# Experts' second layer: four block products of full depth become seven of half depth

## The edit

The stage expup now also uses seven block products: it splits its depth of 512 into two halves of 256, its output and tokens in two as before, and each product is two chunks of 128 deep (24 matmuls instead of 48). Its activation blocks are the four half blocks of the scaled experts' values; their four sums (S1 to S4, 128x1024 each) go into the freed buffer `we` and are made beside its own products. Its four weight sums are made beside the last two products of the stage exp. The splits of its weights for products 1, 2 and 3 run two or three products ahead. All seven products are added to the result, two adds of 128x1024 each, and both adds of a product stand ahead of the next weights' split or sums in VectorE's queue. The loads of x pairs 4 to 7 and of two weight blocks for the second half are issued at later events. The weights of the stage are laid out anew in DRAM, in the same two loads of 1 MB.

```diff
@@ products @@
-PRODUCTS = [(s, i) for s in range(NSTAGE) for i in range(4 if STAGES[s][1] == "expup" else 7)]
+PRODUCTS = [(s, i) for s in range(NSTAGE) for i in range(7)]
...
+def chunks_in(n):
+    return 2 if kind_of(n) == "expup" else 4
...
+S_PLACE, S_AFTER = {}, {}
+T_ID, T_LAST, T_WHEN = {}, [], {}
+_turn, _users = 0, {}
...
+    if kind_of(_n) == "expup":
+        S_PLACE[_n] = ((_turn + _i // 2) % 2, _i % 2)
+        _halves = [S_PLACE[_n]]
...
+        _last = T_LAST[_id - 4] if _id >= 4 else (-2, 0)
+        _beside = _n - {1: 2, 2: 3, 3: 2}.get(_i, 1) if kind_of(_n) == "expup" else _n - 1
+        T_WHEN[_n, _j] = (_beside, 0 if _last[0] < _beside else _last[1] // 2 + 1)
...
+def s_split_beside(n):
+
+    if kind_of(n) == "exp" and PRODUCTS[n][1] == 6:
+        return [n + 1, n + 2]
+    if n == LAST or kind_of(n + 1) == "up0" and PRODUCTS[n][1] == 6 or kind_of(n) == "expup" and PRODUCTS[n][1] == 0:
         return []
-    found = []
-    for j in range(groups_in(n) // 2):
-        before = T_LAST[T_ID[n, j] - 4] if T_ID[n, j] >= 4 else (-2, 0)
-        if when == (0 if before[0] < n - 1 else before[1] // 2 + 1):
-            found.append(j)
-    return found
+    return [n + 1]
...
@@ beside which product the weight sums run @@
-                  4: [(s, "T4", 0), (s, "T4", 1), (s, "T4", 2)]}.get(i, [])
+                  4: [(s, "T4", 0), (s, "T4", 1), (s, "T4", 2)],
+                  5: [(s + 1, "T1", 0), (s + 1, "T2", 0)], 6: [(s + 1, "T3", 0), (s + 1, "T4", 0)]}.get(i, [])
...
@@ views and sources @@
+        up_w11, up_w21, up_w12, up_w22 = (w[:, b, j * 8 * P:(j + 1) * 8 * P] for b in (3, 1) for j in range(2))
+        up_t1, up_t2 = we[:, 2, :], we[:, 3, :]
...
+                return [e_block(b) for b in range(4)]
...
-                return w_half((3, 3, 1, 1)[i], j)
+                return (up_w11, up_w21, up_t2, up_t1, up_w22, up_w12, up_w21)[i]
...
+            return (we[:, 0, :], we[:, 1, :]) if STAGES[s][1] == "expup" else (st[:, 0, :], st[:, 1, :])
...
@@ loads @@
-                        sp.wait_ge(t_ready, t_at(FIRST[s - 1] + (0 if block == "22" else 2), 1))
+                        sp.wait_ge(t_ready, t_at(FIRST[s - 1] + (6 if block == "22" else 5), 0))
...
-                    last = ("exp", 5) if c < 2 else ("exp", 4) if c < 4 else ("expup", 0) if c < 6 else ("expup", 1)
-                    sp.wait_ge(s_ready, S_ID[phase_of(h - 1, *last)] + 1)
+                    last = ("exp", 5) if c < 2 else ("exp", 4) if c < 4 else ("expup", 5 if c < 6 else 6)
+                    sp.wait_ge(s_ready, phase_of(h - 1, *last) + 1)
...
+                    load_x(h + 1, 4)
+                    load_x(h + 1, 5)
+                    load_w(s + 1, "12")
+                    load_x(h + 1, 6)
+                    load_x(h + 1, 7)
                     load_w(s + 1, "22")
...
@@ TensorE @@
-                at, slot = (g % 2 * 4 + p) * P, T_ID[n, g // 2] % 4
+                at, slot = ((g * 2 if kind_of(n) == "expup" else g % 2 * 4) + p) * P, T_ID[n, t_half_of(n, g)] % 4
                 w_hi, w_lo = t_hi[:, slot, at:at + P], t_lo[:, slot, at:at + P]
-                slot = S_ID[n] % 2
-                x_hi, x_lo = s_hi[:, slot, p * TN:(p + 1) * TN], s_lo[:, slot, p * TN:(p + 1) * TN]
+                slot, cols = s_place(n)
+                cols = slice(cols.start + p * TN, cols.start + (p + 1) * TN)
+                x_hi, x_lo = s_hi[:, slot, cols], s_lo[:, slot, cols]
...
-                if kind == "expup":
-                    if i == 0:
-                        wait_taken(pe, phase_of(h, "exp", 5 if g < 2 else 6), 4 + g % 2)
-                    elif i == 1:
-                        wait_taken(pe, phase_of(h, "exp", 6), g)
-                    else:
-                        wait_taken(pe, n - 2, g)
+                if kind == "expup" and i == 0:
+                    wait_taken(pe, phase_of(h, "exp", 5 if g < 2 else 6), 4 + g % 2)
...
-                    fresh = g >= 4 or kind == "expup" or i in (0, 1, 5)
+                    fresh = g >= 4 or i in (0, 1, 5)
                     begun = lora and g >= 2
-                    for p in range(4):
-                        last = product(n, g, p, fresh and p == 0 and not begun, p == 3)
+                    for p in range(chunks_in(n)):
+                        last = product(n, g, p, fresh and p == 0 and not begun, p == chunks_in(n) - 1)
...
@@ VectorE: weight sums @@
+                if name == "T1" and kind == "expup":
+                    e = phase_of(h, "exp", 0)
+                    dve.wait_ge(*loaded["11"])
+                    dve.wait_ge(*loaded["12"])
+                    dve.wait_ge(t_made, TMADE_AT[s - 1, "T4", 2])
+                    dve.wait_ge(t_ready, t_at(e + 2, 2))
+                    out, left, right = up_t1, w12, w11
...
@@ VectorE: order beside each product of the stage @@
+                    for beside in s_split_beside(n):
+                        s_split(beside)
+                    if i in (3, 4):
+                        t_split(n, 0)
+                    if i == 0:
+                        s_sum(s, "S1")
+                        s_sum(s, "S2")
+                    take(dve_own(n)[0])
+                    take(dve_own(n)[1])
+                    if i not in (3, 4):
+                        t_split(n, 0)
+                    if i == 2:
+                        s_sum(s, "S4")
+                    if i == 3:
+                        s_sum(s, "S3")
+                    for what in t_sums_beside(n):
+                        t_sum(*what)
+                    if i == 6 and h + 1 < HALVES:
+                        s_split(n + 1)
+                    continue
```

More of the change, by code:

```diff
@@ L47 @@
 ENDS = (1, 4, 6, 5)
-UP_TO_BLOCK = (0, 2, 3, 1)
 E_BANK = (6, 4, 6, 4, 6, 0, 2)
@@ L80, in groups_of, with t_half_of @@
     return range(2 * j, 2 * j + 2)
-S_ID, S_LAST = {}, []
-T_ID, T_LAST = {}, []
+S_PLACE, S_AFTER = {}, {}
+T_ID, T_LAST, T_WHEN = {}, [], {}
+_turn, _users = 0, {}
 for _n, (_s, _i) in enumerate(PRODUCTS):
-    _up = kind_of(_n) == "expup"
-    if _up and _i >= 2:
-        S_ID[_n] = S_ID[_n - (1 if _i == 2 else 3)]
-    else:
[L92 to L97, removed]
-        else:
[L99 to L105, removed]
-def t_halves(n, when):
-    if kind_of(n) == "expup" and PRODUCTS[n][1] % 2 == 1:
-        return []
-    found = []
-    for j in range(groups_in(n) // 2):
-        before = T_LAST[T_ID[n, j] - 4] if T_ID[n, j] >= 4 else (-2, 0)
-        if when == (0 if before[0] < n - 1 else before[1] // 2 + 1):
-            found.append(j)
-    return found
+    if kind_of(_n) == "expup":
+        S_PLACE[_n] = ((_turn + _i // 2) % 2, _i % 2)
+        _halves = [S_PLACE[_n]]
+    else:
+        S_PLACE[_n] = (_turn, 0)
+        _halves = [(_turn, 0), (_turn, 1)]
+        _turn = 1 - _turn
+    S_AFTER[_n] = max(_users.get(_half, -1) for _half in _halves)
+    _users.update((_half, _n) for _half in _halves)
+    for _j in range(1 if kind_of(_n) == "expup" else groups_in(_n) // 2):
+        _id = T_ID[_n, _j] = len(T_LAST)
+        T_LAST.append((_n, 3 if kind_of(_n) == "expup" else 2 * _j + 1))
+        _last = T_LAST[_id - 4] if _id >= 4 else (-2, 0)
+        _beside = _n - {1: 2, 2: 3, 3: 2}.get(_i, 1) if kind_of(_n) == "expup" else _n - 1
+        T_WHEN[_n, _j] = (_beside, 0 if _last[0] < _beside else _last[1] // 2 + 1)
+def t_halves(n, when):
+    return [half for half in T_ID if T_WHEN[half] == (n, when)]
+def s_split_beside(n):
+    if kind_of(n) == "exp" and PRODUCTS[n][1] == 6:
+        return [n + 1, n + 2]
+    if n == LAST or kind_of(n + 1) == "up0" and PRODUCTS[n][1] == 6 or kind_of(n) == "expup" and PRODUCTS[n][1] == 0:
+        return []
+    return [n + 1]
+def t_half_of(n, g):
+    return 0 if kind_of(n) == "expup" else g // 2
 def t_sums_beside(n):
@@ L187, in dve_after @@
         return [("eadd", n, k) for k in range(len(E_ADDS[i]))] + ([("scale", n, 2)] if i == 6 else [])
-    return [] if kind == "expup" and i == 3 else dve_half(n, 1)
+    return [] if kind == "expup" and i == 6 else dve_half(n, 1)
 def dve_post(n):
@@ L201, in dve_own @@
     kind, i = kind_of(n), PRODUCTS[n][1]
-    if kind == "exp" or kind == "expup" and i == 3:
+    if kind == "exp" or kind == "expup" and i == 6:
         return [dve_half(n, 0), dve_half(n, 1)]
@@ L251 @@
 S_ORDER = {"S1": 1, "S2": 2, "S4": 3, "S3": 4}
-SUMMED_STAGES = [s for s in range(NSTAGE) if STAGES[s][1] != "expup"]
 def s_at(s, name):
-    return 4 * SUMMED_STAGES.index(s) + S_ORDER[name]
+    return 4 * s + S_ORDER[name]
 def build(nc, x_pairs, x_t, idx, cond_t, b_upgate, b_down, lora_a, lora_b, keys_t, wq_t,
@@ L375, in bank_of @@
             s, i = PRODUCTS[n]
-            if STAGES[s][1] == "expup":
-                return 4 * (i % 2) + g
             if g >= 4:
@@ L385, in to_block @@
         def to_block(n):
-            s, i = PRODUCTS[n]
-            return UP_TO_BLOCK[i] if STAGES[s][1] == "expup" else TO_BLOCK[i]
+            return TO_BLOCK[PRODUCTS[n][1]]
```

(128 more changed lines are left out.)

6 lines of the change are left out of this document (removed).

## The program it belongs to

```python
x = x + ffn0(einsum('bct,bcd->bdt', x, L0_cond_weights[itok]))      # silu(x1) * x2, then w3
y = x @ W + (x @ A[itok]) @ Bm[itok]                                # conditioned linear layer with LoRA
base = y @ W_org.T
coeffs = softmax(mean_s(y) @ Wq.T @ keys.T / sqrt(128))             # per sample, 8 experts
h = einsum('bsi,eir->bser', y, lora_down)                           # experts' first layer, 8 x 64 = 512 wide
delta = einsum('be,bser,ero->bso', coeffs, h, lora_up)              # experts' second layer, depth 512
out = x + base + delta                                              # x is 32 x 64 x 1024, float32
```

## Where the time went without the edit

| | |
|---|---|
| time, median of 3 runs | 1001.23 us (1001.08 to 1001.4) |
| profiled execution, its own time | 999.71 us |
| its span | 998.0 us |
| granted TensorE clock, share of full | 0.999 |
| TensorE (PE) busy | 989.2 us, 99%, 4768 matmuls |
| VectorE (DVE) busy | 743.1 us, 74%, 578 instructions |
| ScalarE (ACT) busy | 391.3 us, 39% |
| product matmuls 128x512 | 3 groups of 1360, mean 389 to 391 ns each |
| x pairs, 512 KB, issue to landing | 6.4 us |
| up weights, 1024 KB, issue to landing | 4.8 us |

### Profiler output for the unedited kernel

How to read it: one execution, slowest core, us unless ns; L and a number is a source line. 1 busy time by engine, 2 the same in 40 slices (tenths; PEclk the granted TensorE clock), 3 DMA queues, 4 the chain that set the end, 5 groups by cost and what they waited for, 6 DMA issues and landing times.

```text
span 998.0 us, 12355 instructions
## 1 busy us (share of the span) xinstructions
PE 989.2 (99%) x4768; PEld 815.9 (82%) x4768; DVE 743.1 (74%) x578; ACT 391.3 (39%) x349; POOL 39.1 (4%) x65
## 2 busy tenths in 40 slices
PE   8999999999999999999999999999999999999997
PEld 7888888888887888888898888888888878888886
DVE  2977977998866889674436888789885859878641
ACT  7553653543344333331055544543433532424110
POOL 2600000000000000000100000000000000000011
PEclk9999999999999999999999999999999999999999
DMA  9022044034014001425211211521330230031012
GB/s 356 3 91 100 1 166 171 22 108 167 1 43 155 14 1 64 164 90 180 115 43 43 84 43 46 208 85 33 119 145 2 84 127 0 1 106 43 1 64 106
DMA packets 22986, 84.68 MB, mean 85 GB/s; under 512 B 2691, under 2 KB 6803, under 8 KB 17043
## 3 DMA queue, kind: packets, MB, share of 16 engines
q1 hardware_dynamic: 20450, 75.24, 20.8%
q0 software_dynamic: 2400, 8.41, 2.2%
q10 hardware_dynamic: 80, 0.26, 0.1%
HBM read 75.51 MB, written 8.39 MB: 84 GB/s over the span
## 4 chain that ended last, share of the span: by engine, by line
PE 98%; issue 1%; DMA 0%; POOLq 0%; DVE 0%; POOL 0%; SPq 0%
PE banks L653 31%; PE banks L654 31%; PE banks L655 31%; PE banks L749 3%; PE banks L714 2%; PE banks L732 1%; DMA cond_sb<-cond_t_in 0%; DVE r L1017 0%; PE banks L762 0%; POOLq L1166 0%; POOL out_t L631 0%; PE banks L778 0%; POOL mix L464 0%; PE banks L772 0%; SPq L469 0%
## 5 line engine op out<-in xcount | busy, mean ns | idle before, releaser
L653 PE MATMUL banks<-s_hi,t_hi 128*128 128x512 f32 x1360 | 531.7, 391 | 0.0
L654 PE MATMUL banks<-s_lo,t_hi 128*128 128x512 f32 x1360 | 529.5, 389 | 0.0
L655 PE MATMUL banks<-s_hi,t_lo 128*128 128x512 f32 x1360 | 529.2, 389 | 0.0
L653 PEld LDWEIGHTS banks<-s_hi,t_hi 128*128 128x128 f32 x1360 | 255.3, 188 | 56.6 <-issue 3.8
L655 PEld LDWEIGHTS banks<-s_hi,t_lo 128*128 128x128 f32 x1360 | 255.3, 188 | 53.2
L654 PEld LDWEIGHTS banks<-s_lo,t_hi 128*128 128x128 f32 x1360 | 255.3, 188 | 52.5
L1017 DVE TENSOR_TENSOR r<-banks,r 128x1024 f32<-128x1024 f32 x92 | 111.4, 1219 | 97.7 <-PE banks L655 93.1
L919 DVE TENSOR_TENSOR t_lo<-w,t_hi 128x1024 fp32r<-128x1024 f32 x132 | 156.5, 1218 | 5.1 <-ACT t_hi L849 5.1
L830 ACT CAST s_hi<-st 128x2048 fp32r<-128x2048 f32 x40 | 76.5, 1913 | 198.0 <-PE banks L655 145.7
L849 ACT CAST t_hi<-w 128x1024 fp32r<-128x1024 f32 x132 | 133.3, 1048 | 49.0 <-PE banks L655 48.9
L830 ACT CAST s_hi<-r 128x2048 fp32r<-128x2048 f32 x34 | 65.0, 1913 | 203.3 <-PE banks L655 178.2
(11 more groups left out here) (70 smaller groups left out, 356.4 us busy)
## 6 DMA issues: line engine op xcount, KB each, us to landing
w<-w_up_in SPq DMA_DIRECT2D x16, 1024.0 KB, 4.8
w<-w_base_in SPq DMA_DIRECT2D x10, 1024.0 KB, 4.7
w<-w_down_in SPq DMA_DIRECT2D x8, 1024.0 KB, 5.4
r<-x_t_in SPq DMA_DIRECT2D x8, 1024.0 KB, 6.2
w<-w_lin_in SPq DMA_DIRECT2D x8, 1024.0 KB, 5.1
out_t<-r POOLq DMA_DIRECT2D x16, 512.0 KB, 3.2
we<-w_expin_in SPq DMA_DIRECT2D x10, 512.0 KB, 4.6
st<-x_pairs_in SPq DMA_DIRECT2D x8, 512.0 KB, 6.4
```

The lines of the kernel that those rows point to most:

```text
L653: pe.matmul(out, w_hi, x_hi, start=start, stop=False, skip_group_check=True)
L654: pe.matmul(out, w_hi, x_lo, start=False, stop=False, skip_group_check=True)
L655: return pe.matmul(out, w_lo, x_hi, start=False, stop=stop, skip_group_check=True)
```

## Expected

The prediction took TensorE to bound the kernel: 1001.2 us, less 10.9 for 48 matmuls removed from expup, plus 0.5 for short waits, gives 990.8 us, with a range of 989.9 to 993.2.

## On the chip

Run time went down by 1.1%.

| | before | after |
|---|---|---|
| time, median | 1001.15 us (1000.94 to 1001.4, 4 runs) | 989.77 us (989.35 to 989.98, 4 runs) |
| ratio after / before | | 0.989, 95% interval 0.9878 to 0.9902 |
| profiled execution, its own time; span | 999.71; 998.0 us | 989.98; 988.3 us |
| TensorE busy, matmuls | 989.2 us, 4768 | 978.5 us, 4720 |
| VectorE busy, instructions | 743.1 us, 578 | 789.4 us, 622 |

The account below looks back on a forecast made before the run.

Parts of the forecast that it names:

- TensorE bounds the kernel, so matmuls are worth their full distance: Whole kernel: chain 98% TensorE, VectorE waits for it before every add in expup; removed matmuls gain 0.227 us each.
- Half a full-depth product, 24 matmuls, takes 5.44 us, and 24 go away in each half, so 10.9 us: Stage expup: from 192 to 168 matmuls in each half, 48 fewer in all, at 0.227 us each, 10.9 us.
- VectorE's list, 30 or 31 operations of 1.14 us, fits in the 38.1 us of the stage's seven products: Expup, each half: VectorE's operations take 34 to 35 us of 38.1; tightest is the last product's weight split, about 0.3 us.
- The prediction's strongest way to the other side: Expup, both halves: VectorE or its ScalarE handshakes late, five of seven products wait, 11.4 us, time 1001.7 us; slower 0.02.
- The weight sums moved into the stage ahead fit where VectorE idles: Exp's last products: the moved sums add about 3 x 1.14 us each where VectorE idles 1.79 + 4.21 us.
- The later loads have time to land: Later loads of x and weights have the stage's end and the mixing of 14.29 us to land in.
- An allowance of 0.5 us for short waits: Added to the forecast time for short waits: 1001.2 - 10.9 + 0.5 = 990.8 us.

## Review

### Why the prediction was right, and where it was off

The main cause of the measured gain of 11.4 us (1001.15 to 989.77) is the number of matmuls: 48 fewer, each worth its full distance of 0.227 us (from the start of one to the start of the next), 10.9 us. Two runs show it from both sides. The new kernel with 48 matmuls put back took 1001.21 us, 1.0005 times the kernel before (0.9995 to 1.0014). The kernel before with 48 matmuls left out took 990.66 us, 0.9893 times (0.9876 to 0.9909), and the change itself 0.989. The matmuls put back cost 11.4 us, those left out gave 10.1 (from 1000.72, the median of 25 runs of the kernel before). In the trace the two stretches with the experts' second layer are 5.40 us shorter each, 10.8 us in all, and the stretch between them is the same within 0.01 us.

- **TensorE bounds the kernel, so matmuls are worth their full distance:** right. The chain is 98% TensorE before and after, and no TensorE wait arose in the changed stage.
- **Half a full-depth product, 24 matmuls, takes 5.44 us, and 24 go away in each half, so 10.9 us:** right; the trace gives 10.8. Note what the size was taken from: the distance of two adds with 24 matmuls between them, not the mean length of 389 ns of one matmul, which overlaps the next.
- **VectorE's list, 30 or 31 operations of 1.14 us, fits in the 38.1 us of the stage's seven products, closest at the last product's weights' split, by about 0.3 us:** right, though both numbers are a little off. The trace has 29 operations in the stage (14 adds, 5 splits of activations, 4 sums, 4 splits of weights, 2 left over), and the closest point had 0.16 us: the split ended at 976.86, the product's first matmul started at 977.02. With one more VectorE operation beside each of five products a half, the kernel took 998.8 us: four products of the second half began 0.75, 1.51, 0.33 and 1.36 us late. So the fit was real and close. One extra operation beside five of seven products gives most of the gain back, 9.0 of 11.4 us. The prediction's strongest way to the other side was that five of seven products each wait for one more operation, 11.4 us in all; its price was about right, and it did not happen because the list was not that long.
- **The weight sums moved into the stage ahead fit where VectorE idles:** right. VectorE's two idle stretches at the end of that stage went from 1.79 and 4.21 us to 0.59 and 1.95, 3.5 us less in all, about three operations, and TensorE did not wait there.
- **The later loads have time to land:** right for TensorE, and more narrowly than it sounded. The second half's last weight block is issued at 490.47 us, after x pairs and another block, and lands after 11.7 us; before, such a block landed within 5.0 us. VectorE waited 1.24 us for it, and TensorE did not wait in turn. It is harmless only because the product's own adds stand ahead of the sum that waits. With the sums ahead of the adds, the kernel took 998.97 us: 7.4 us of a TensorE wait in the mixing, and 3.0 us more because the clock was halved after it.
- **An allowance of 0.5 us for short waits:** this is the term that was mis-sized. There was none: all of TensorE's waits are at the start. The plan laid against the queue had already found none, and the allowance was added in spite of it. Without it the sum is 990.3 us, 0.5 us from the 989.77 measured; with it the range began at 989.9 and missed the median by 0.1 us.
- **The last 0.5 us** (11.4 measured against 10.9) isn't assigned. The start of the program differs by up to 2.5 us between executions of the same code (the point where lin begins was 251.58 and 254.09 us), and medians of 4 runs carry some of that. The 25 later runs of the kernel before have a median 0.43 us lower, 1000.72, and against that the gain would be 10.95 us; they are not of the same occasion, so this shows only that the remainder is about as large as the difference between two medians of the same kernel. The range of the prediction should have had room for it on both sides.

The time of 1.22 us of one 128x1024 operation on VectorE and its start-to-start distance of 1.14 us are different things, and a list of operations that follow one another is to be added up with the second. An operation that reads what the one before it wrote starts later: 1.33 us behind it in the kernel after (947.16 to 948.49, one sum on the other). The Trainium skill, page "VectorE: DVE Perf Modes", section on the TRN2 errata, gives (N + 151) / 0.96 ns for a float32 tensor_tensor, 1224 ns for N = 1024, and the trace agrees (mean 1219 for the adds); its other form, 58 + N cycles from SBUF, comes to an estimate of 1127 ns, near the 1135 ns between starts in the trace.

### What to carry to other kernels

When one engine is the chain, a cut in its instruction count pays in full as long as every other engine's ordered list fits in the shorter time: lay that list out in queue order with start-to-start distances, product by product, and look for the smallest slack, since an average busy share (80% here) does not show that one more operation beside five of seven products would cost 9 us. The plan's smallest slack was 0.3 us and the trace's 0.16, so a fit this close is to be looked up in the trace afterwards. Put operations that free a resource for the bounding engine ahead of those that may wait for a transfer. If the layout finds no wait, don't add one by feeling; widen the range by the spread of the part that varies by itself, here the start.

### What the runs showed of the hardware that was not expected

- One idle stretch of 7.4 us of TensorE cost 10.4 us: the granted clock was 0.50 in the stretch behind it, 0.81 in the next and 1.00 after that, and the mixing's remaining 96 pieces took 13.72 us instead of 10.72 (96 / 128 of the 14.29 us that the whole mixing takes in the kernel before). This was seen with the next sums placed ahead of the product's own adds. Waits of at most 1.4 us, with five splits a half done twice, left the clock at 1.00 in every stretch of 5 us of the second half's stage. The Trainium skill, page "TensorE: Matmul & The Clock Gate", section on the HAM clock gate, has an idle TensorE fall from 2.4 to 1.2 GHz until it has been busy again; this trace agrees (0.50 behind the idle stretch, 1.00 from 515 us on).
- A 1 MB weight block took about twice as long to land, or more, when it was issued right after other loads; that these held it up is the likely cause and was not tested by a run of its own. In the kernel after, the DMA engines were busy throughout from 486 to 502 us (share 0.97 to 1.04 in each stretch of 4 us). The loads of the up weights between the halves, in the kernel before and then in the kernel after:

```profile
DMA to landing us min/median/max: 4.7/4.9/5.0
```

```profile
DMA to landing us min/median/max: 9.5/10.6/11.7
```
